# Layers 0 to 2: half of the mixture of experts goes through 15 tiles of sorted rows

## The edit

In layers 0 to 2 chunk 0's dense experts are gone. Each of the 512 tokens has two chosen experts, so there are 1024 (token, expert) pairs. A small product with a triangular matrix counts each pair's rank within its expert (`rk`, in attention slot 90), VectorE turns that into a row number, and GpSimd scatters the normalised rows to a DRAM buffer `sent` by 8 indirect DMAs, sorted by expert and padded to tiles of 128 rows, at most 15. They come back in four loads and are transposed (`ht`). Fifteen tile slots take the place of the 16 slots of chunk 0's experts. For each, GpSimd copies the gate and up weights (128x512) of the tile's expert, at an address read at run time, from the resident `w_all` to one of six places; TensorE does 4 fp32 products of 128 columns, ScalarE a tanh, VectorE two operations (silu times up, twice over), TensorE 2 fp32 products with the down weights, and ScalarE scales by 0.5 and puts it out; the result is stored to a DRAM buffer `made`. After the last tile GpSimd gathers the 8 x 128 rows of the tokens by 8 indirect DMAs, and VectorE adds them to `x`, weighted (`combine`, in slots -11 and -10 of the next layer). Chunk 1 stays dense and stands behind the tiles. All 8 experts' weights of a layer are now resident in SBUF, each place loaded for the next layer after its last use. Positions of the small work of the next layer move: its first norm from slot -14 to -10. The scratch space of the dynamic DMAs is set to 2048 bytes.

```diff
 
 LAG_RECIP, LAG_T, LAG_SPREAD, LAG_PV, LAG_O, LAG_DOWN = 1, 3, 3, 5, 6, 2
+LAG_BACK = 3
+
+
+TILES_MAX = 2 * CT + NE - 1
+ROWS_MAX = (TILES_MAX + 1) * P
+W_ALL = 2 * FF + 2 * DM
+STAGE_OF = [0, 1, 2, 3, 4, 5, 0, 1, 2, 3, 4, 5, 2, 3, 4]
...
 POSITIONS = {
-    ("qk_split", 0): -65, ("qk_split", 1): -40, ("norm", 0, 0): -14, ("tr", 0, 0): -12,
-    ("qk", 0, 0, 0): (-11, 2, 3, 4), ("qk", 0, 2, 0): (-9, 2, 3, 4),
...
 POSITIONS_LAST = {
-    ("qk_split", 0): -62, ("qk_split", 1): -60, ("norm", 0, 0): -25, ("tr", 0, 0): -22,
...
-        experts = [(c, e) for c in range(1 if l == LAST else NCH) for e in range(NE)]
-        for n, (c, e) in enumerate(experts):
+        else:
+            for i in range(TILES_MAX):
+                put(("tile", l, i))
+        for e in range(NE):
             for fh in range(2):
-                put(("gu", l, c, e, fh))
-                if fh == 0 and 1 <= n < len(experts) - 1:
-                    slots[-1]["gu_split"] = l * NCH * NE + n + 1
+                put(("gu", l, 0 if l == LAST else NCH - 1, e, fh))
+                if fh == 0 and 1 <= e < NE - 1:
+                    slots[-1]["gu_split"] = l * NE + e + 1
...
+        w_all = cut(NE * W_ALL)
+        w_of = w_all.rearrange("p (e n) -> p e n", n=W_ALL)
+
+
+        idle = prob_t[:, 0].rearrange("p a b c d -> p (a b c d)")
+        tile_gate = idle[:, 0:512].rearrange("p (a b) -> p a b", a=2)
+        tile_a = idle[:, 512:1280].rearrange("p (a b) -> p a b", a=3)
+        tile_y = idle[:, 1280:1792].rearrange("p (a b) -> p a b", a=4)
+        back = idle[:, 1792:2816].rearrange("p (a b) -> p a b", b=DM)
+
+
+        stages = [half[:, n, :] for n in range(2) for half in unsplit] + [
+            idle[:, 2816 + n * 2 * FF:2816 + (n + 1) * 2 * FF] for n in range(2)]
+
+        def together(i):
+
+            return (moved[0], moved[1], hT, moved[0])[i][:, 0:CW]
...
             def load_expert(j):
-                sp.dma_start(w_stage[:, j % R_STAGE, :], w_gate_up[j // (NCH * NE) * NE + j % NE])\
-                    .then_inc(s_we[j % R_STAGE], 16)
-
-            def load_down(l):
-                sp.dma_start(wd[:, :, :], w_down[l]).then_inc(s_wd, 16)
+
+                if j >= NE:
+                    sp.wait_ge(s_dn, j - NE + 1)
+                sp.dma_start(w_of[:, j % NE, :], w_experts[j * P:(j + 1) * P, :]).then_inc(s_we[j % NE], 16)
+
+            def load_group(ev):
+
+                _, l, i = ev
+                n = len(group_tiles(i))
+                if i == 0:
+                    sp.wait_ge(s_scatter, 16 * 2 * CT * (l + 1))
+                    sp.wait_ge(s_tiles_at, l + 1)
+                else:
+                    sp.wait_ge(s_side, SIDE["ht", l, i - 1] + 1)
+                sp.dma_start(gathered[:, 0:n * DM].rearrange("p (t d) -> p t d", d=DM),
+                             sent[i * CT * P:(i * CT + n) * P, :].rearrange("(t p) d -> p t d", p=P))\
+                    .then_inc(s_load, 16)
+
+            def store_tile(i):
+
+                t = TILES[i][2]
+                sp.wait_ge(s_ev, CHUNK["back", i] + 1)
+                sp.dma_start(made[t * P:(t + 1) * P, :], tile_y[:, i % 4, :]).then_inc(s_store[i % 4], 16)
 
             for i in range(2):
...
+            def scatter(l):
+                if l == 0:
+                    pool.wait_ge(s_zeros, 16 * (TILES_MAX + 1) // CT)
+
+                pool.wait_ge(s_rows_of, l + 1)
+                pool.wait_ge(s_load, 16 * CT * l)
+                for t in range(CT):
+                    for choice in range(2):
+                        pool.indirect_dma_start(
+                            sent, bass.IndirectOffsetOnAxis(ap=row_of[:, choice * CT + t:choice * CT + t + 1], axis=0),
+                            hn[:, t, :], None).then_inc(s_scatter, 16)
+
+            stage_regs = [pool.alloc_register(f"staged{i}") for i in range(TILES_MAX)]
+
+            def stage_weights(i):
+                _, l, t = TILES[i]
+                if t == 0:
+
+                    pool.wait_ge(s_tiles_at, l + 1)
+                    pool.load(stage_regs, expert_at[0:1, 0:TILES_MAX])
+                    for e in range(NE):
+                        weights_here(pool, l * NE + e)
+                    if l:
+                        pool.wait_ge(s_gu, first_gu(l))
+                before = staged_before(i)
+                if before is not None:
+                    pool.wait_ge(s_tg, before + 1)
+                elif STAGE_OF[t] >= CT:
+                    pool.wait_ge(s_pv, first_unit(l + 1) // 4 - 1)
+                at = nc.s_assert_within(pool.snap(stage_regs[t]), 0, (NE - 1) * W_ALL)
+                pool.tensor_copy(stages[STAGE_OF[t]], w_all[:, bass.ds(at, 2 * FF)]).then_inc(s_wt, 1)
+
+            def gather(l):
+
+                for q in range(4):
+                    pool.wait_ge(s_store[q], 16 * len([i for i in range(first_tile_of(l + 1)) if i % 4 == q]))
+                for choice in range(2):
+                    for t in range(CT):
+                        n = choice * CT + t
+                        pool.indirect_dma_start(
+                            back[:, n, :], None, made, bass.IndirectOffsetOnAxis(ap=row_of[:, n:n + 1], axis=0))\
+                            .then_inc(s_gather[choice], 16)
+
             for k in range(NS):
+                if rank_at(k - 1):
+                    l = rank_at(k - 1)[1]
+                    scatter(l)
+                    for t in range(CT):
+                        stage_weights(first_tile_of(l) + t)
+                t = main_at(k, "tile")
+                if t and t[2] + CT < TILES_MAX:
+                    stage_weights(TILE[t] + CT)
+                if gather_at(k) is not None:
+                    gather(gather_at(k))
                 m = main_at(k - LAG_DOWN, "gu")
                 if m and m[4] == 1:
...
+            def rank(ev):
+
+
+                l, chunk = ev[1], slice(0, CT)
+
+                dve.wait_ge(s_side, SIDE[ev] + 1)
+                dve.tensor_copy(ranks, side_bank[:, 0:(CT + 1) * NE].rearrange("p (t e) -> p t e", e=NE))\
+                    .then_inc(s_sf, 1)
+                dve.wait_ge(s_sf, SIDE[ev] + 1)
+                step(dve.tensor_tensor(over, ranks[:, CT, :].unsqueeze(2).to_broadcast([P, NE, CT]),
+                                       full[:, :].unsqueeze(1).to_broadcast([P, NE, CT]), ALU.is_gt))
+                step(dve.tensor_reduce(tiles_of_e[:, :], over, AX.X, ALU.add))
+                step(dve.tensor_tensor(below, tiles_of_e[:, :].unsqueeze(1).to_broadcast([P, NE, NE]), less[:, :, :],
+                                       ALU.mult))
+                step(dve.tensor_reduce(first_tile[:, :], below, AX.X, ALU.add))
+                dve.tensor_tensor(begun, tile_no[:, :].unsqueeze(2).to_broadcast([P, TILES_MAX + 1, NE]),
+                                  first_tile[:, :].unsqueeze(1).to_broadcast([P, TILES_MAX + 1, NE]), ALU.is_ge)
+                step(dve.scalar_tensor_tensor(out=places, in0=first_tile[:, :].unsqueeze(1).to_broadcast([P, CT, NE]),
+                                              scalar=float(P), in1=ranks[:, 0:CT, :], op0=ALU.mult, op1=ALU.add))
+                dve.tensor_reduce(begun_sum, begun, AX.X, ALU.add)
+                dve.tensor_tensor(picked[:, 0:CT, :], comb[:, chunk, :], places, ALU.mult)
+                step(dve.tensor_tensor(picked[:, CT:2 * CT, :], pr[:, chunk, :], places, ALU.mult))
+                step(dve.tensor_reduce(slot_of[:, :], picked, AX.X, ALU.add))
+                dve.tensor_copy(row_of[:, :], slot_of[:, :]).then_inc(s_rows_of, 1)
+                dve.tensor_scalar(expert_at[:, :], begun_sum, -1.0, float(W_ALL), ALU.add, ALU.mult)\
+                    .then_inc(s_tiles_at, 1)
...
+            def tile_product(i):
+                src = bank(TILE_BANKS[i][0])
+
+                dve.wait_ge(s_th, i + 1)
+                if i - first_tile_of(TILES[i][1]) >= 3:
+                    dve.wait_ge(s_t, CHUNK["back", i - 3] + 1)
+                dve.scalar_tensor_tensor(out=tile_a[:, i % 3, :], in0=tile_gate[:, i % 2, :], scalar=1.0,
+                                         in1=src[:, 0:FF], op0=ALU.add, op1=ALU.mult).then_inc(s_tm, 1)
+
+                dve.wait_ge(s_tm, i + 1)
+                dve.tensor_tensor(tile_a[:, i % 3, :], tile_a[:, i % 3, :], src[:, FF:2 * FF], ALU.mult)\
+                    .then_inc(s_ta, 1)
+
+            def combine_tiles(l, choice):
+
+                dve.wait_ge(s_gather[choice], 16 * CT * (l + 1))
+                if choice:
+
+                    dve.wait_ge(s_vs, vs[0])
+                for t in range(CT):
+                    dst = x[:, t, :]
+                    ins = dve.scalar_tensor_tensor(out=dst, in0=back[:, choice * CT + t, :],
+                                                   scalar=wtop[:, t, choice:choice + 1], in1=dst,
+                                                   op0=ALU.mult, op1=ALU.add)
+                    if not choice:
+                        ins.then_inc(s_vs, 1)
```

(159 more changed lines are left out.)

167 lines of the change are left out of this document (129 added, 38 removed), and 16 rows, old and new, of tables (POSITIONS, POSITIONS_LAST).

## The program it belongs to

```python
def _moe(x, wr, wg, wu, wd):              # E = 8 experts, K = 2, H = 128, FF = 256
    probs = softmax(x @ wr)
    topv, topi = top_k(probs, 2)
    topv = topv / sum(topv)
    comb = sum(one_hot(topi, 8) * topv[..., None], axis=-2)
    for e in range(8):
        h = silu(x @ wg[e]) * (x @ wu[e])
        out = out + comb[..., e:e + 1] * (h @ wd[e])
    return out

for l in range(4):
    x = clip(x + attention(rms(x, ln1_w[l]), wq, wk, wv, wo), -100, 100)   # 16 heads of 64, 4 kv heads, causal
    x = clip(x + _moe(rms(x, ln2_w[l]), wr, wg, wu, wd), -100, 100)
```

## Where the time went without the edit

| | before |
|---|---|
| median of 3 runs | 1353.48 us |
| the profiled execution, its own time | 1349.47 us |
| its span on the slowest core | 1347.8 us |
| spans of the 8 cores | 1343.6 to 1347.8 us |
| PE busy / weight loads | 1233.2 us (92%) / 980.3 us (73%) |
| DVE busy | 950.2 us (70%) |
| ACT busy | 985.5 us (73%) |
| POOL busy | 131.1 us (10%), 147 instructions |
| chain that ended last | PE 58%, DVE 16%, issue 15%, ACT 8% |

### One profiled run, no edit

The page is one execution under the profiler, slowest core; times in us unless marked ns, Lnnn a source line. Parts: engine busy times, 40 slices in busy tenths (PEclk is TensorE's granted clock), DMA queues, the critical chain, the costliest instruction groups (busy, mean ns, idle before and its releaser), DMA issues.

```text
span 1347.8 us, 25471 instructions; the slowest of 8 cores (1343.6 to 1347.8 us)
## 1 busy us (share of the span) xinstructions
PE 1233.2 (92%) x8190; PEld 980.3 (73%) x8190; DVE 950.2 (70%) x2350; ACT 985.5 (73%) x2461; POOL 131.1 (10%) x147
## 2 busy tenths in 40 slices
PE   8887799999999979989999999889999999988997
PEld 4666576777778867767777787667777778876776
DVE  6688889777535788887665368898876644557844
ACT  4656888878865678887787566888878874757864
POOL 2353000000002210000000032100000001220002
PEclk9898999999999999999999999999999999998998
DMA  4002221001001222110010023221101001121101
GB/s 130 2 1 87 50 56 38 25 13 34 9 27 56 79 75 50 44 37 23 19 29 19 18 62 90 62 53 44 27 21 25 25 13 44 48 79 39 45 13 28
DMA packets 35650, 55.08 MB, mean 41 GB/s; under 512 B 7616, under 2 KB 16832, under 8 KB 35008
## 3 DMA queue, kind: packets, MB, share of 16 engines
q1 hardware_dynamic: 35520, 53.44, 15.1%
HBM read 32.05 MB, written 0.13 MB: 24 GB/s over the span
## 4 chain that ended last, share of the span: by engine, by line
PE 58%; DVE 16%; issue 15%; ACT 8%; DMA 1%; POOL 1%; SPq 0%; ACTq 0%; DVEq 0%; POOLq 0%
PE ps_o L2139 12%; PE ps_t L2114 10%; PE ps_s L2095 7%; PE ps_s L2096 6%; PE ps_t L2177 5%; PE ps_s L1978 3%; PE ps_s L1980 3%; PE ps_s L1979 3%; ACT arena L1190 3%; DVE ps_s L1666 2%; PE ps_o L2058 2%; DVE arena L1327 2%; DVE arena L712 1%; DVE qs L1653 1%; DVE arena L1638 1%
## 5 line engine op out<-in xcount | busy, mean ns | idle before, releaser
L1666 DVE CUSTOM_DVE_ANT_0 ps_s<-ps_s,masks 128x1024 f32<-128x1024 f32 (+7 forms) x416 | 320.7, 782 | 94.3 <-PE ps_s L2096 93.2
L1167 ACT ACTIVATE arena<-ps_t 128x512 f32<-128x512 f32 (+3 forms) x624 | 295.1, 517 | 105.3 <-PE ps_t L2114 104.6
L1190 ACT ACTIVATE arena<-ps_s,negmax 128x1024 f32<-128x1024 f32 (+7 forms) x416 | 322.4, 775 | 38.0 <-DVE negmax L1666 34.4
L2114 PE MATMUL ps_t<-ident,arena 128*128 128x128 f32 x1920 | 282.3, 276 | 11.3 <-ACT arena L1167 4.6
L2114 PEld LDWEIGHTS ps_t<-ident,arena 128*128 128x128 f32 x1920 | 222.7, 141 | 54.4 <-issue 33.0
L2095 PE MATMUL ps_s<-k_hi,qs 128*128 128x512 f32 (+2 forms) x624 | 242.4, 392 | 20.8 <-ACT arena L1190 18.5
L2139 PE MATMUL ps_o<-arena 128*64 128x256 f32 x1920 | 230.2, 384 | 6.2 <-issue 5.8
L2096 PE MATMUL ps_s<-k_lo,qs 128*128 128x512 f32 (+2 forms) x624 | 214.0, 353 | 0.0
L2139 PEld LDWEIGHTS ps_o<-arena 128*64 128x64 f32 x1920 | 131.4, 136 | 78.0 <-issue 23.6
L2095 PEld LDWEIGHTS ps_s<-k_hi,qs 128*128 128x128 f32 x624 | 118.4, 190 | 67.3 <-issue 48.0
L1703 DVE TENSOR_TENSOR arena<-arena,ps_s 128x512 f32<-128x512 f32 (+1 forms) x112 | 72.4, 647 | 94.8 <-ACT arena L1204 90.6
(11 more groups left out here) (261 smaller groups left out, 1763.3 us busy)
## 6 DMA issues: line engine op xcount, KB each, us to landing
arena<-arena SPq DMA_DIRECT2D x316, 64.0 KB, 2.0
arena<-w_gate_up SPq DMA_DIRECT2D x56, 256.0 KB, 2.7
wqkv<-w_attn SPq DMA_DIRECT2D x28, 192.0 KB, 2.4
arena<-w_down SPq DMA_DIRECT2D x4, 1024.0 KB, 6.2
wo<-w_o SPq DMA_DIRECT2D x28, 128.0 KB, 2.1
wlay<-w_layer SPq DMA_DIRECT2D x4, 133.0 KB, 4.9
hT<-u_feat SPq DMA_DIRECT2D x2, 256.0 KB, 4.8
x<-u_tok SPq DMA_DIRECT2D x1, 512.0 KB, 6.8
```

The costliest lines, as they stand in the source:

```text
L1167: act.activation(prob_t[:, quad, p, hh, k0:k1, :], ps_t[:, ch % 2, 0:(k1 - k0) * P].rearrange("p (k n) -> p k n", n=P), ACT.Copy).then_inc ...
L1190: act.activation(prob[:, n % R_PROB, 0:w], scores_of(n, 0, w), ACT.Exp, scale=-1.0, bias=negmax[:, n % R_ROW:n % R_ROW + 1], accum_out=row ...
L1666: dve.tensor_tensor_reduce(out=scores_of(n, 0, w), in0=scores_of(n, 0, w), in1=mask, scale=1.0, scalar=3e38, op0=ALU.add, op1=ALU.min, acc ...
L2114: ins = pe.transpose(ps_t[:, ch % 2, k % CT * P:(k % CT + 1) * P], prob[:, n % R_PROB, k * P:(k + 1) * P], ident[:, :])
```

## Timing with the edit

The kernel now needs 1.2% more time.

The changed kernel takes 1370.4 us (median of 10 runs, 1362.69 to 1446.53) against 1354.56 us for the kernel before in the same runs: a ratio of 1.0116, 95% interval 1.008 to 1.0153. The kernel is slower, where 1328 us was forecast.

The account below looks back on a forecast made before the run. TensorE was taken to bound the kernel: 38 us removed less 22 and 3 added leaves 13 a layer, less 2 and 3 gives 8, 25 us for three layers in 1353: 1328 us, range 1300 to 1360.

Parts of the forecast that it names:

- the sum: TensorE's time per layer: 38 us removed, 22 and 3 added, 2 and 3 taken off, net gain 8 us.
- The step that failed: Return after the tiles: eight indirect gathers in GpSimd's queue, each DMA taken as 1 us of GpSimd.
- the rival: Indirect DMAs 2 to 3 us, copies 2 us a tile: 15 us lost a layer, about 1370 us; slower's chance 0.16.
- the gain of 8: Net gain forecast for each layer, 8 us, or 25 us for three layers.
- The tiles and the removed experts: Chunk 0's expert stretch: 38 us of dense experts removed, 15 tiles at 1.46 us add 22 us.
- GpSimd's copy: Weight copy per tile: one operand less than the 1.29 us add, so should keep below a tile's 1.46 us.
- filling and draining: Short tile pipeline (tanh, two VectorE operations, down product): 2 us taken off a layer.
- The transposes and ranks: Added TensorE work: fifteen transposes at 0.15 us and the ranks, 3 us more a layer.
- The return: Store and eight indirect gathers before the combine, VectorE waiting and holding up the dense gates: 3 us off a layer.

## Looking back

### Why the prediction was wrong

The forecast was 1328 us, a gain of 25. The changed kernel lost 16.

**The main cause of the slowdown was not in the sum: GpSimd's indirect DMAs delay TensorE's signals on the four cores of one die.** While the eight scatter DMAs ran (and less often the eight of the gather), VectorE and ScalarE of these cores stood idle for a product that was over, up to 7.6 us at a time in the changed kernel and up to 10.4 us with the batch entries exchanged. On core 1 of the changed kernel VectorE's masks stood in such waits for 19.6 us in all and ScalarE's copies for 17.6 us. The 16 attention units that run beside the scatter (units 88 to 103) grew by 2.3 to 9.5 us a layer there, and by 0.2 us on the other die where its clock was not lowered. With scatter and gather both replaced by plain DMAs of the same size the kernel took 1342.3 us, beside 1364.9 us for the changed kernel on the same chip: 22.6 us, more than the whole loss. With the row numbers in order but the DMAs still indirect it took 1369.4 us. With the scatter plain but still issued by GpSimd the stretch lost at most 0.3 us, on the die whose signals were still late during the indirect gather. So for the scatter neither the scattered rows nor GpSimd's queue is the cause, but the indirect form. The gather was made plain only together with its move to SyncE, so for it these two were not told apart.

**The step that failed, as to direction: an indirect DMA was priced by GpSimd's time alone.** That time was right. One takes 0.96 us and 0.3 us stands before the next, eight about 10 us; the rival feared 2 to 3 us each. The gather of core 4, layer 1:

```profile
788.40 1.06 POOL L1179 DMA_INDIRECT arena<-made,row_of  x1 [13.64 <-DMA made<-arena]
...
797.68 0.94 POOL L1179 DMA_INDIRECT arena<-made,row_of  x1 [0.30 <-issue]
```

What the sum lacked was what they do to the other engines, and that could not be read from a trace without any. The rival, slower indirect DMAs and slower copies, named 1370 us and so met the time, but by luck. GpSimd's copies took 0.6 us on average, not 2, and the combine did not wait 10 us longer. Its own sum does not give 1370 either: 8 us a layer for the tiles and 10 us for the wait turn the gain of 8 into a loss of 10 a layer, not 15, and three such layers end at about 1383 us.

**The tiles and the removed experts: right.** The prediction took 1.46 us of TensorE for a tile (four fp32 products and two down products). Where nothing else stands between them, tiles of core 5 follow each other at 1.34 us:

```profile
775.98 1.06 PE L2572 MATMUL ps_s<-moved,unsplit 128*128 128x128 f32 x8
776.87 0.61 PE L2583 MATMUL ps_t<-arena 128*128 x4
777.32 1.06 PE L2572 MATMUL ps_s<-moved,unsplit 128*128 128x128 f32 x8
```

That GpSimd's copy would stay below a tile held too. The whole stretch of chunk 0's experts shows the gain. From the first product of chunk 0's experts to the first of chunk 1's, core 5, layer 1, before and then changed:

```profile
749.00:795.90 46.90, 46.90 (x298) 39.52 (x298) 19.85 (x42) 25.10 (x58) 8.74 (x7) 0.96 0.16 41
```
```profile
747.50:780.70 33.20, 31.45 (x268) 28.20 (x269) 18.03 (x55) 14.62 (x42) 7.60 (x12) 1.00 0.12 33
```

Measured from the last attention unit's exponential to that first product, with the indirect DMAs left out, the stretch fell from 46.4 us to between 33.4 and 33.7 us in each of the three layers (medians of the eight cores), 13 us a layer. The forecast for it was 14: 38 removed, 22 for the tiles and 2 for filling and draining.

**The transposes and ranks: somewhat too dear.** 3 us a layer were counted; attention units 104 to the last grew by 0.9 to 1.5 us and units 88 to 103, where they had no late signals, by 0.3 us at most.

**The return: the term that was mis-sized.** Even without any indirect DMA the gain was 12 us (1342.3 against 1354.2 us), not 25. The tiles and transposes together came out as forecast (34.5 us in three layers, 33 in the sum), so what is missing lies in the rest, which the sum priced at 3 us a layer, 9 in all, as VectorE standing before the combine. That wait was small. On core 5 it was 0.36 us for the last gathered rows, on core 0 once 2.3 us, and on no other core of the changed kernel was there one:

```profile
446.39 1.14 DVE L2106 SCALAR_TENSOR_TENSOR x<-arena,wtop,x 128x128 f32<-128x128 f32 x4 [0.36 <-DMA arena<-made,row_of]
```

The price was paid elsewhere. The next layer's norm and projections had been moved back, partly into attention, behind the combine; the prediction saw the moved places and gave them no term. Without indirect DMAs the rest cost about 25 us, by the profiled executions. The first 16 units of layers 1 and 2 took 7.6 and 7.4 us more, and the dense experts of chunk 1, though work had been moved out of them, 0.3 us more, 0.7 us less and 4.5 us more; the remaining 6 us are in small pieces. With the moved places alone in the kernel before, it took 1361.1 us instead of 1354.9 (ratio 1.0044, interval 1.0026 to 1.0061): 6 us. There the dense experts of chunk 1 had become 5.8, 3.4 and 1.7 us shorter. In the changed kernel they share their stretch with the combine and the gather, and TensorE idles more there. Core 5, layer 1, from the first gate product of chunk 1 to the last, changed and then before:

```profile
780.70:827.00 46.30, 39.94 (x209) 32.89 (x208) 29.29 (x69) 24.77 (x57) 17.66 (x15) 0.93 0.28 80
```
```profile
795.90:840.30 44.40, 40.80 (x230) 34.90 (x230) 34.87 (x78) 31.17 (x73) 11.73 (x9) 0.97 0.31 82
```

TensorE is idle for 6.4 us instead of 3.6, at a mean granted clock of 0.93 instead of 0.97. How much of this belongs to each neighbour was not separated.

**What stays open.** Why an indirect DMA holds back TensorE's signals, and why on one die alone, is not known. The traces of the affected cores also lack records: of the 385 that core 4 has for the scatter's semaphore, core 1 has 78. With no indirect DMA no core lacks them. The path of the records may therefore be part of it. The Trainium skill, NOTIFIC — the notification-queue block, section 7.1, says that a full queue of notifications drops new records, overwrites old ones or stalls their producer, by its settings; the missing records would fit a loss, and whether a producer was stalled no run here shows. Every time in this document is that of a recorded execution. A run that is not recorded per core was not made, so whether the kernel loses as much without recording is not shown.

### What to carry to other kernels

An indirect DMA has a price beyond its issue time: look at what the other engines do while it runs, core by core and die by die, since the slowest core sets the time. Here the kernel with plain ones was 22.6 us faster than the one with indirect ones. It leaves the sorting out, so it shows the price and does not replace them. Where rows could be moved by plain DMAs or by a small product with a selection matrix, which was not tried here, compare that first. The Trainium skill, DMA: Bandwidth & Descriptors, section SWDGE vs HWDGE vs iDMA, gives irregular transfers to GpSimd and plain ones to SyncE or ScalarE. This kernel kept to that, and plain DMAs cost nothing beside the attention from either engine (0.3 us at most in that stretch from SyncE and from GpSimd). When a change moves other work to make room for itself, that move is a term of the sum, here 6 us in the kernel before, and it can be run alone.

### What the hardware showed that was not expected

- During GpSimd's indirect DMAs the signals of finished TensorE products arrived late, with waits of 4.23 and 5.96 us in one scatter and of 6.74 us with the rows in order, on the four cores of one die: cores 0 to 3 on one chip and 4 to 7 on another. On the first chip it was the same die whichever batch entry it held. The four cores of the other die, with the same instructions, lost 0.3 us at most.
- The late signals were held back and then came together: products that ended at 302.58, 302.79, 303.50 and 304.42 us were signalled at 309.28 to 309.43 us, while signals of VectorE and GpSimd in between were recorded within 0.02 us of the ends of their instructions.
- The batch entries exchanged on another chip looked like proof that the data matter, as now the other die lost; with and without the exchange on one chip, the same die lost.
- The same 64 KB by each of eight plain DMAs of GpSimd left the 16 attention units beside them within 0.3 us of the kernel before.
